# Convolution phase: the negated means of the tapped frames move from VectorE to ScalarE, and four operations on gamma and beta move ahead of the taps

## What was changed

ScalarE makes the means of the steps from 2 on, between `bend(v, 0, 3)` and `square(v, 1, 3)`; VectorE no longer does. The first two means stay on VectorE. The four operations that give gamma's size and beta over it stand no longer behind the first two `fill`s: two stand before VectorE waits for the turned weights, two before it waits for the taps that TensorE lays out. TensorE's two waits on `setup` count accordingly.

```diff
@@ scalar engine
+            def mean(w):
+
+                act.wait_ge(tap_done, 2 * w + 2)
+                act.wait_ge(full_done, 2 * w)
+                act.activation(tap_mean[:], tap_sum[:], ACT.Copy, scale=-1.0 / C).then_inc(mean_done, 1)
+
@@
                 square(v, 1, 1)
                 bend(v, 0, 0)
                 bend(v, 0, 3)
+                if v + 2 < STEPS:
+                    mean(v + 2)
                 square(v, 1, 3)
                 root(v, 1)
                 bend(v, 0, 1)
@@ vector engine
+            done(dve.scalar_tensor_tensor(size[:], gam[:], -1.0, gam[:], ALU.mult, ALU.max))
+            done(dve.tensor_scalar(size[:], size[:], TINY, None, ALU.max))
             dve.wait_ge(w_turned, 1)
             done(dve.tensor_copy(w_t[0:KS, :], bank[0:KS, 0, 0, :]))
+            done(dve.reciprocal(shift[:], size[:]))
+            done(dve.tensor_tensor(shift[:], shift[:], bet[:], ALU.mult))
             dve.wait_ge(taps_full, 1)
             done(dve.tensor_copy(taps[:], bank[:, 0, 1:3, :]))
@@
                 fill(w, w, 1)
 
-            done(dve.scalar_tensor_tensor(size[:], gam[:], -1.0, gam[:], ALU.mult, ALU.max))
-            done(dve.tensor_scalar(size[:], size[:], TINY, None, ALU.max))
-            done(dve.reciprocal(shift[:], size[:]))
-            done(dve.tensor_tensor(shift[:], shift[:], bet[:], ALU.mult))
             done(dve.tensor_copy(shift_h[:], shift[:]))
@@
                 add(v, 0, 3)
                 if v + 2 < STEPS:
-                    mean(v + 2)
                     fill(v + 2, v % 2, 0)
                 levels(v, 1)
@@ tensor engine
-            pe.wait_ge(setup, 6)
+            pe.wait_ge(setup, 8)
@@
-            pe.wait_ge(setup, 10)
+            pe.wait_ge(setup, 14)
```

## The computation

```python
x = jnp.swapaxes(top_feat.reshape(b * n, t, c), 1, 2)
y = lax.conv_general_dilated(x, conv_w, window_strides=(1,), padding='VALID',
                             dimension_numbers=('NCH', 'OIH', 'NCH'), feature_group_count=c)
y = y + conv_b[None, :, None]
y = jnp.swapaxes(y, 1, 2)
mu = jnp.mean(y, axis=-1, keepdims=True)
var = jnp.mean(jnp.square(y - mu), axis=-1, keepdims=True)
ln = (y - mu) * lax.rsqrt(var + LN_EPS) * ln_gamma + ln_beta
act = jnp.where(ln >= 0, ln, NEG_SLOPE * ln)
out = jnp.mean(act, axis=1)
```

## Where the time went without the edit

| what | value |
|---|---|
| time, median of 3 runs | 5442.14 us (5441.42 to 5450.29) |
| the profiled execution: its time, its span | 5438.83 us, 5436.8 us |
| busy share of the span: TensorE, VectorE, ScalarE, GpSimd | 88%, 83%, 66%, 46% |
| busy in 4600 to 5100 us: TensorE, VectorE, ScalarE, GpSimd | 443.85, 486.58, 426.10, 450.24 us |
| `mean` on VectorE (L1498), all 208 of them | 135 ns at least, 160 ns median, 1104 ns at most |
| a step without `finish` (from one `mean` to the next at 4801.57 and 4811.97) | 10.40 us |
| a step with `finish` (from one `mean` to the next at 4402.95 and 4414.81) | 11.86 us |
| GpSimd in the latter, 4402.34 to 4412.97 | no idle time but 0.09 us before 4403.71 |
| idle time of ScalarE in 4000 to 5000 us before `std_high_part`, `bend` of a bank, `high_part` | 58.8, 45.0, 32.3 us |

### Profiler output for the unedited kernel

How to read it: one execution, slowest core, us unless ns; L and a number is a source line. 1 busy time by engine, 2 the same in 40 slices (tenths; PEclk the granted TensorE clock), 3 DMA queues, 4 the chain that set the end, 5 groups by cost and what they waited for, 6 DMA issues and landing times. The chain is left out here.

```text
span 5436.8 us, 74771 instructions
## 1 busy us (share of the span) xinstructions
PE 4807.7 (88%) x23424; PEld 3596.0 (66%) x23424; DVE 4498.9 (83%) x7803; ACT 3603.2 (66%) x7666; POOL 2525.4 (46%) x1665
## 2 busy tenths in 40 slices
PE   7999899999999995777777779888898989898987
PEld 6888788888888883555555545555555555565555
DVE  4333599999999994776677889999999999999998
ACT  3333488888888883332222368888888888888887
POOL 1000000000000003333444358898989898989897
PEclk9999999999999997888888889999999999999999
DMA  5665433333333332322222244444444444444443
GB/s 186 209 213 196 145 94 94 94 94 94 94 94 94 94 94 103 101 93 93 93 93 96 94 127 133 145 142 145 141 148 138 145 140 149 138 148 138 148 138 123
DMA packets 471609, 684.66 MB, mean 126 GB/s; under 512 B 99889, under 2 KB 230961, under 8 KB 471218
## 3 DMA queue, kind: packets, MB, share of 16 engines
q1 hardware_dynamic: 471218, 679.89, 40.6%
HBM read 478.43 MB, written 201.33 MB: 125 GB/s over the span
## 5 line engine op out<-in xcount | busy, mean ns | idle before, releaser
L1623 PE MATMUL p_bank<-p_g_h,p_win 128*128 128x512 f32 (+1 forms) x3328 | 1421.5, 427 | 96.1 <-DVE p_total L1533 84.0
L1623 PE MATMUL p_bank<-p_g_l,p_win 128*128 128x512 f32 (+1 forms) x3328 | 1320.2, 397 | 0.0
L1362 POOL TENSOR_TENSOR p_total<-p_total,p_bent 128x512 f32<-128x512 f32 x800 | 1145.5, 1441 | 212.8 <-ACT p_bent L1427 212.8
L1623 PEld LDWEIGHTS p_bank<-p_g_h,p_win 128*128 128x128 f32 (+1 forms) x3328 | 632.4, 190 | 463.6 <-issue 278.7
L1352 POOL TENSOR_TENSOR p_g_l<-p_full,p_g_h 128x512 fp32r<-128x512 f32 (+1 forms) x416 | 709.9, 1707 | 91.1 <-ACT p_g_h L1394 78.2
L613 DVE TENSOR_REDUCE p_nmax<-p_score 128x1 f32<-128x1024 f32 x512 | 625.1, 1221 | 121.1 <-PE p_score L492 121.1
L430 POOL TENSOR_TENSOR p_res<-p_folded,p_rinv 128x256 f32<-128x256 f32 x128 | 78.4, 613 | 1386.0 <-DVE p_rinv L633 1385.1
L580 ACT ACTIVATE p_e_h<-p_turned 128x512 fp32r<-128x512 f32 x1024 | 556.4, 597 | 232.1 <-PE p_turned L504 231.7
L1623 PEld LDWEIGHTS p_bank<-p_g_l,p_win 128*128 128x128 f32 (+1 forms) x3328 | 635.5, 191 | 100.7
L620 DVE TENSOR_TENSOR p_e_l<-p_turned,p_e_h 128x512 fp32r<-128x512 f32 x1024 | 655.3, 681 | 10.2 <-ACT p_e_h L580 1.7
L570 ACT ACTIVATE p_expd<-p_score,p_nmax 128x1024 f32<-128x1024 f32 x512 | 574.5, 1122 | 10.6 <-DVE p_nmax L613 10.6
(11 more groups left out here) (194 smaller groups left out, 8386.4 us busy)
## 6 DMA issues: line engine op xcount, KB each, us to landing
p_win<-chosen SPq DMA_DIRECT2D x416, 256.0 KB, 2.8
p_win<-chosen SPq DMA_DIRECT2D x416, 192.0 KB, 3.1
p_f_win<-feat_rows SPq DMA_DIRECT2D x208, 256.0 KB, 3.7
p_f_win<-feat_rows SPq DMA_DIRECT2D x208, 192.0 KB, 4.1
p_x_tok<-in_x SPq DMA_DIRECT2D x16, 2048.0 KB, 10.9
qk_hi<-p_qk_out SPq DMA_DIRECT2D x64, 512.0 KB, 2.7
qk_lo<-p_qk_out SPq DMA_DIRECT2D x64, 512.0 KB, 3.6
v_split<-p_v_out SPq DMA_DIRECT2D x64, 512.0 KB, 3.2
```

The source lines that it names most:

```text
L1362: pool.tensor_tensor(row, row, bent[:, g, j - 1, :], ALU.add).then_inc(pool_added, 1)
L1623: ins = pe.matmul(bank[:, g, j, :], win[rows, v % 2, c, t * P:(t + 1) * P], gg[rows, v % 2, c, :], start=c == 0 and part == 0, stop=c == 1 ...
```

## A guess before measuring

The prediction took ScalarE's gapless run to bound the convolution's steps without `finish`, and GpSimd to cap gains in those with it. Its terms summed as 5442 + 28 - 3 - 4 = 5463 us, range 5436 to 5478 us.

## On the chip

About level: a run takes 0.21% less time than it did.

The changed kernel takes 5432.14 us (median of 9 runs, 5426.09 to 5443.02), the kernel before 5443.08 us beside it: the ratio is 0.9979, with a 95% interval of 0.9970 to 0.9988. It is faster by 11 us, or 0.2%, where 5463 us was forecast. The profiled execution has a span of 5424.1 us, against 5436.8 us.

What follows compares the result with a forecast made beforehand.

Steps and rivals of the forecast that it cites:

- Steps without `finish`: About 150 ordinary steps: the new instruction in ScalarE's gapless run adds 0.19 us each, +28 us.
- The path: Without `finish`, it runs through ScalarE, gapless from `bend(v, 0, 0)` to `high_part`; the new instruction delays `root`, `std_high_part`, `levels` and `low`.
- VectorE's saved `mean` gains nothing: Steps without `finish`: the 0.16 us VectorE saves is lost again waiting for ScalarE's high part.
- Steps with `finish`: 56 steps: only GpSimd's 0.09 us gap can be won, 56 x 0.06 = -3 us; ScalarE hides its extra instruction.
- GpSimd's work caps the gain: Steps with `finish`: GpSimd has no idle time except 0.09 us, so at most that gap is won.
- an earlier `fill` only changes places with a GpSimd operation: Steps with `finish`: `mean` and `fill` wait for GpSimd operations, so moving `fill` earlier wins at most the 0.09 us gap.
- the opposite case of the forecast: Steps with `finish`: `levels` starts 0.7 us earlier, -39 us; ordinary steps lose 15 us; near 5414 us. Over 0.2% faster: 0.16.
- The start: Reciprocal and product fit into VectorE's 3.94 us wait for TensorE; two size operations stay on the path; about -4 us once.

## Review

### Why the prediction was wrong

**The main cause.** In the 56 steps in which GpSimd also finishes a tile of the batch before (the steps with `finish`), two limits lay close together. One is VectorE's chain, at 11.87 us per step: its 128x2 `mean` waited for a GpSimd operation (0.70 us for 0.16), let the next GpSimd operation go first, and `fill` waited for that one too (1.77 us for 0.75). The other is GpSimd itself, which has eight operations in such a step, each of 1.28 us at its shortest, and waits within some of them for VectorE. The change takes away the first: `levels` starts 1.31 us earlier and 26 of the steps fall to 10.5 or 10.6 us. GpSimd stays fully loaded, as the windows of 50 us within these steps show, first before, then after the change (busy us of TensorE, weight loads, VectorE, ScalarE and GpSimd, then TensorE's clock):

```profile
3500.00:3550.00 50.00, 40.99 (x178) 26.23 (x176) 49.24 (x99) 39.77 (x94) 49.69 (x35) 1.00 0.35 118
```

```profile
3500.00:3550.00 50.00, 42.56 (x174) 27.68 (x175) 45.02 (x90) 38.89 (x98) 49.69 (x35) 0.93 0.37 115
```

GpSimd is busy for 49.69 of 50 us in both and makes 35 operations in both, while VectorE's busy time falls by 4.2 us. After the first two short steps of a batch TensorE meets GpSimd's backlog and waits for the low parts. One such stall, and the sum of these waits of TensorE between 3200 and 5420 us, which the trace of before has none of:

```profile
3512.76 0.55 PE L1630 MATMUL p_bank<-p_g_h,p_win 128*128 128x512 f32 x1 [1.64 <-POOL p_g_l L1352]
...
PE p_bank L1630 <- POOL p_g_l L1352: 52.8, 50, 1.7
```

Of the 1.3 us per short step, over seven batches only 7.3 us in all remained: spread over the 56 steps, the pace went from 11.87 to 11.87 - 7.3 / 56 = 11.74 us, which is GpSimd's. Both limits were shown by taking work away. With a useless 128x2 VectorE operation put back in the place of `mean`, the steps went back to 11.87 us. With one GpSimd operation per step less (the multiplication of `finish` left out), the changed kernel took 5362.6 us with all these steps at 10.5 us. The kernel before, with the same left out, took 5473.5 us, as VectorE's `mean` and `fill` still held it up.

**Steps without `finish`, forecast +28 us, measured nothing: the failed step.** The forecast gave the new ScalarE instruction a pitch of 0.19 us, estimated from `root` (0.21 us), and held ScalarE's run to be without a gap, so that each of these steps would grow by 0.19 us. The mean costs 0.10 us of pitch, and `std_high_part` had been waiting for TensorE by up to 0.17 us, which no idle entry showed, so that `bend` to `std_high_part` fell from 0.75 to 0.65 us and the step stayed at 10.40 us. With a second such activation the step grew by 0.03 us only. Both the size and the slack were wrong. The path was right where there is no slack: the first step of a batch took 9.89 us with the mean on VectorE, at best 9.97 us with it on ScalarE, and 10.06 us with it there twice; but there are only seven such steps. That VectorE's saved `mean` gains nothing was right too: VectorE now waits 0.37 us for the high part.

**Steps with `finish`, forecast -3 us, measured -7.3 us.** That GpSimd's work caps the gain was right. But "an earlier `fill` only changes places with a GpSimd operation" missed that VectorE was a second limit. `levels` did start earlier, as the opposite case of the forecast had it (0.7 us; it was 1.3), GpSimd's backlog could be carried for two steps, and once per batch about 1 us is kept.

**The start, forecast -4 us, measured -4.1 us.** The four operations on gamma and beta, moved ahead of the taps, gave it: reciprocal and product fit into VectorE's wait for the taps. The time to the first high part fell by 3.1 us and step 0 by 1.0 us. The steps to that sum differ from the forecast: the second operation on the size takes 0.43 us in its new place, ahead of GpSimd's first low part, where it had taken 1.39 us beside GpSimd; and two later operations, now beside GpSimd, take 1.66 and 1.12 us for 0.69 and 0.16. With the four operations moved and all means left on VectorE, step 0 fell by 1.9 us and the kernel took 5438.5 us against 5442.6, with an interval that also holds no gain.

**The half clock**, not foreseen, costs little: with TensorE's stalls filled by useless matmuls it vanished, and the kernel took 5437.0 us, no less. GpSimd idles 0.63 us in the eight steps with `finish` of each batch with the half clock as without it. The seven stretches of twelve steps around them take 134.9 to 137.3 us; were all as short as the shortest, 5 us more would be gained, which is an estimate of what TensorE's stalls and the half clock together can have cost. The sum by the measured terms is -3.1 - 1.0 - 7.3 = -11.4 us, against the 11 us of the runs. That they meet so well is luck in part, as the rest of the two profiled runs holds a loss of 3.6 us and a late load of features in the kernel before of 4.4 us, which cancel.

### What to carry to other kernels

A small instruction can cost far more than its span: here a 128x2 VectorE operation of 0.16 us cost 1.3 us, because it waited for GpSimd and gave GpSimd the next turn as well, and moved to ScalarE the same arithmetic cost 0.10 us. Look at an instruction's shortest and longest duration, not its mean, before weighing its removal. Then ask which limit lies right behind the one removed: here GpSimd's 49.69 busy of 50 us said beforehand that little could be kept. Such a figure is a warning and no proof, because VectorE's 49.24 of 50 us in the same stretch held waiting; only taking work away told them apart. And a chain "without gaps" may hold waits too short to be listed; the pitch between two instructions, set against their shortest pitch elsewhere, shows them.

### What the hardware showed that was not expected

- Taking one GpSimd operation of 1.28 us out of each of 56 steps made the kernel before slower by 29 us (5444.2 to 5473.5 us): the order in which VectorE and GpSimd fall on one another mattered more than the amount of work.
- TensorE's clock fell to half (1.2 GHz) 21 times between 3500 and 5400 us, for 3.4 or 6.8 us each. Each time TensorE had idled for 1.63 to 1.66 us just ahead of the fall. At half clock matmuls of 128x512 followed one another in 0.43 us instead of 0.23 us. Before the change, with gaps up to 0.95 us in the same stretches, TensorE stayed at full clock. With the stalls partly filled (longest gap 1.22 us) it stayed at full clock.
- A ScalarE activation of 128x2 has a span of 0.20 us and a pitch of 0.10 us.
